# The second phase's last layer norm scaled on ScalarE, with the four engines' order of a turn rewritten

## The diff under test

Before, DVE scales the last layer norm: four `tensor_scalar` instructions (subtract the mean, multiply by 1/std). After, GpSimd makes two more small tiles (mean times 1/std, and its negative), and ACT scales with four `activation` instructions, with that negative as bias and 1/std as scale. The order of the pieces in the turn of all four engines is rewritten; the first batch's turn, which stands outside the bodies, is unchanged.

```diff
@@ -365,6 +365,7 @@
         squared.act_body(Batch(LASTB, 1))
+        squared.act_norm2(Batch(LASTB, 1))
@@ -488,7 +489,6 @@
         squared.dve_stats2(last_b)
-        squared.dve_norm2(last_b)
         squared.dve_out(last_b)
@@ -1393,46 +1394,44 @@
     def pe_body(b, begun=False):
 
         n, more = b.next(), b.number + 1 < NB
+        if more:
+            pe_qkv(n, 0)
         if not begun:
             pe_scores(b, 0)
         if more:
-            pe_qkv(n, 0)
             pe_qkv(n, 1)
-        pe_fq(b, 1)
-        if more:
-            pe_qkv(n, 2)
         pe_expert(b, 0, 0)
         pe_scores(b, 1)
         if not begun:
             pe_state(b, 0)
         if more:
+            pe_qkv(n, 2)
             pe_qkv(n, 3)
+            pe_y1T(n)
+        pe_fq(b, 1)
+        pe_expert(b, 0, 1)
         pe_fq(b, 2)
         pe_values(b, 0)
-        if more:
-            pe_y1T(n)
-        pe_expert(b, 0, 1)
-        pe_state(b, 1)
+        pe_values(b, 1)
         pe_scores(b, 2)
         pe_expert(b, 1, 0)
-        pe_values(b, 1)
+        pe_fq(b, 3)
+        pe_state(b, 1)
         if more:
             pe_logits(n)
-        pe_fq(b, 3)
-        pe_values(b, 2)
         pe_scores(b, 3)
         pe_expert(b, 1, 1)
+        pe_state(b, 2)
         pe_wT(b)
-        if more:
-            pe_rank(n)
-        pe_state(b, 2)
+        pe_values(b, 2)
+        if more:
+            pe_turn_qk(n, 0)
         if b.number + 2 < NB:
             pe_xT(n.next())
         if more:
-            pe_turn_qk(n, 0)
+            pe_rank(n)
+            pe_turn_qk(n, 1)
         pe_values(b, 3)
-        if more:
-            pe_turn_qk(n, 1)
         pe_bias(b)
         pe_out(b)
 
@@ -1522,39 +1521,47 @@
         act.wait_ge(s["ym"].sem, s["ym"].by(b.prev()))
         nc.scalar.activation(wT[:], src[0:TT * E, 0:P], ACT.Copy).then_inc(s["wT"].sem, 1)
 
-    def act_body(b, begun=False):
-
-        n, more = b.next(), b.number + 1 < NB
+    def act_norm2(b):
+        act.wait_ge(s["nb2"].sem, s["nb2"].by(b))
+        act.wait_ge(s["zg"].sem, s["zg"].by(b.prev()))
+        for c in range(TT):
+            nc.scalar.activation(z[:, c, :], ysum[:, c, :], ACT.Identity, bias=nb2[:, c:c + 1], scale=rstd2[:, c:c + 1]).then_inc(s["z2"].sem, 1)
+
+    def act_body(b, before=True, begun=False):
+
+        n, p, more = b.next(), b.prev(), b.number + 1 < NB
         if not begun:
             act_square(b, 0)
+        act_square(b, 1)
+        if more:
+            act_square_qk(n)
+            act_y1T(n)
         act_fqT(b, 1)
-        act_square(b, 1)
-        if more:
-            act_square_qk(n)
+        if more:
+            act_rsqrt(n)
+        act_fqT(b, 2)
         act_zT(b, 0)
-        act_fqT(b, 2)
-        if more:
-            act_rsqrt(n)
-            act_y1T(n)
+        act_zT(b, 1)
         act_square(b, 2)
         act_fqT(b, 3)
+        if before:
+            act_norm2(p)
+        if more:
+            act_gate(n)
+        act_square(b, 3)
         if more:
             act_vm(n, 0)
             act_vm(n, 2)
-        act_zT(b, 1)
-        if more:
-            act_gate(n)
+            act_double(n)
+        act_wT(b)
+        if more:
+            act_qm(n)
         act_zT(b, 2)
-        act_square(b, 3)
-        act_wT(b)
-        if more:
-            act_double(n)
-            act_qm(n)
         act_zT(b, 3)
+        if more:
+            act_kT(n)
         if b.number + 2 < NB:
             act_xT(n.next())
-        if more:
-            act_kT(n)
 
     def pool_mask(b, c, zero):
 
@@ -1607,6 +1614,10 @@
         nc.gpsimd.tensor_tensor(rstd2[:], mv2[:, :, 1], lneps[:, 0:TT], ALU.add).then_inc(s["veps2"].sem, 1)
         pool.wait_ge(s["veps2"].sem, s["veps2"].by(b))
         nc.gpsimd.tensor_tensor(rstd2[:], rstd2[:], mhalf[:, 0:TT], ALU.pow).then_inc(s["rstd2"].sem, 1)
+        pool.wait_ge(s["rstd2"].sem, s["rstd2"].by(b))
+        nc.gpsimd.tensor_tensor(mr2[:], mv2[:, :, 0], rstd2[:], ALU.mult).then_inc(s["mr2"].sem, 1)
+        pool.wait_ge(s["mr2"].sem, s["mr2"].by(b))
+        nc.gpsimd.tensor_scalar(nb2[:], mr2[:], -1.0, 0.0, ALU.mult, ALU.add).then_inc(s["nb2"].sem, 1)
 
     def pool_gain(b):
         pool.wait_ge(s["z2"].sem, s["z2"].by(b))
@@ -1618,20 +1629,19 @@
         n, p = b.next(), b.prev()
         if not begun:
             pool_mask(b, 0, zero)
-        if more:
-            pool_xxn(n)
         if before:
             pool_rstd2(p)
         pool_mask(b, 1, zero)
         if more:
-            pool_res(n)
             pool_newton(n)
+            pool_cos(n)
         pool_mask(b, 2, zero)
-        if more:
-            pool_cos(n)
         if before:
             pool_gain(p)
         pool_mask(b, 3, zero)
+        if more:
+            pool_xxn(n)
+            pool_res(n)
 
     def pool_zero():
         for i in two:
@@ -1776,15 +1786,9 @@
         for c in range(TT):
             nc.vector.bn_stats(stats2[:, c, :], ysum[:, c, :]).then_inc(s["stats2"].sem, 1)
         dve.wait_ge(s["stats2"].sem, s["stats2"].by(b))
-        dve.sem_inc(alone, 1)
+        dve.wait_ge(s["mr2"].sem, s["mr2"].by(b.prev()))
         for c in range(TT):
             nc.vector.bn_aggr(mv2[:, c, :], stats2[:, c, :]).then_inc(s["mv2"].sem, 1)
-
-    def dve_norm2(b):
-        dve.wait_ge(s["rstd2"].sem, s["rstd2"].by(b))
-        dve.wait_ge(s["zg"].sem, s["zg"].by(b.prev()))
-        for c in range(TT):
-            nc.vector.tensor_scalar(z[:, c, :], ysum[:, c, :], mv2[:, c, 0:1], rstd2[:, c:c + 1], ALU.subtract, ALU.mult).then_inc(s["z2"].sem, 1)
 
     def dve_residual(b):
 
@@ -1805,45 +1809,44 @@
         n, p = b.next(), b.prev()
         if before:
             dve_ym(p)
-            dve_residual(p)
-        dve_fq(b, 2)
-        if before:
-            dve_stats2(p)
-        if more:
-            dve_qkv(n, 0)
-            dve_qkv(n, 1)
         if not begun:
             dve_fk(b, 1)
         if more:
+            dve_qkv(n, 0)
+        if before:
+            dve_residual(p)
+            dve_stats2(p)
+        dve_fq(b, 2)
+        if more:
+            dve_qkv(n, 1)
+        dve_expert(b, 0, 0)
+        dve_state(b, 0)
+        if more:
             dve_qkv(n, 2)
-        dve_expert(b, 0, 0)
+            dve_qkv(n, 3)
+        dve_fk(b, 2)
+        if more:
+            dve_ms(n)
         dve_fq(b, 3)
-        if more:
-            dve_qkv(n, 3)
-        if before:
-            dve_norm2(p)
-        dve_state(b, 0)
-        if more:
-            dve_ms(n)
-        dve_fk(b, 2)
         dve_expert(b, 0, 1)
         if more:
             dve_qn(n)
+            dve_swap(n)
+        dve_expert(b, 1, 0)
+        if more:
+            dve_gate(n)
         dve_state(b, 1)
-        dve_expert(b, 1, 0)
-        if more:
-            dve_swap(n)
-            dve_gate(n)
+        if more:
             dve_rope(n)
             dve_gate_sum(n)
+        dve_expert(b, 1, 1)
+        dve_state(b, 2)
         if before:
             dve_out(p)
-        dve_state(b, 2)
-        dve_expert(b, 1, 1)
-        if more:
-            dve_fq(n, 1)
+        if more:
             dve_fk(n, 0)
             dve_rank(n)
+            dve_fq(n, 1)
 
     phase = Phase()
     phase.signals = [*s.values(), zeroed, *stored]
```

More of the change, by code:

```diff
@@ L1185, in squared_attention_and_experts @@
     stats2, mv2, rstd2 = sb("stats2", [P, TT, 6]), sb("mv2", [P, TT, 2]), sb("rstd2", [P, TT])
+    mr2, nb2 = sb("mr2", [P, TT]), sb("nb2", [P, TT])
     RING, B_ST = [bank[0], bank[2], bank[4], bank[3]], bank[5]
@@ L1201, in squared_attention_and_experts @@
         pick=1, best=1, oh=1, ohb=1, loc=1, keep=1, w=1, carry=1, wT=1, acc=TT * E, ym=1,
-        stats2=TT, mv2=TT, veps2=1, rstd2=1, z2=TT, zg=1, zo=1, outs=1).items()}
+        stats2=TT, mv2=TT, veps2=1, rstd2=1, mr2=1, nb2=1, z2=TT, zg=1, zo=1, outs=1).items()}
     def added(c, e):
@@ L1523, in act_wT @@
         nc.scalar.activation(wT[:], src[0:TT * E, 0:P], ACT.Copy).then_inc(s["wT"].sem, 1)
-    def act_body(b, begun=False):
-        n, more = b.next(), b.number + 1 < NB
+    def act_norm2(b):
[5 more added lines that the diff above has]
+        n, p, more = b.next(), b.prev(), b.number + 1 < NB
         if not begun:
             act_square(b, 0)
-        act_fqT(b, 1)
         act_square(b, 1)
@@ L1533, in act_body @@
             act_square_qk(n)
-        act_zT(b, 0)
-        act_fqT(b, 2)
+            act_y1T(n)
+        act_fqT(b, 1)
         if more:
             act_rsqrt(n)
-            act_y1T(n)
+        act_fqT(b, 2)
+        act_zT(b, 0)
+        act_zT(b, 1)
         act_square(b, 2)
         act_fqT(b, 3)
+        if before:
[3 more added lines that the diff above has]
+        act_square(b, 3)
         if more:
@@ L1543, in act_body @@
             act_vm(n, 2)
-        act_zT(b, 1)
-        if more:
-            act_gate(n)
-        act_zT(b, 2)
-        act_square(b, 3)
+            act_double(n)
         act_wT(b)
         if more:
-            act_double(n)
             act_qm(n)
```

(34 more changed lines are left out.)

## The computation

```python
x  = L0_attn_x                      # (16, 512, 128) float32
xn = layernorm(x)
# squared attention: 16 heads of 8, causal, pattern = square(scores / 8)
attn = xn + z @ Wo.T                # q and k: bias, rms norm, rotary
# softmax attention across the 16 rows, then layer norm (ln1) -> y1
# experts: 8, top 1 gate, capacity 1024; y1 + moe(y1), then layer norm:
mu = mean(s, -1); v = mean((s - mu) ** 2, -1)      # s = y1 + moe(y1)
y2 = (s - mu) * rsqrt(v + 1e-5) * ln2_g + ln2_b
return x + attn + y2
```

## Baseline

| what | value |
|---|---|
| median of 3 runs | 733.08 us (732.5 to 739.49) |
| the profiled execution: its time | 739.01 us |
| the profiled execution: its span | 737.3 us |
| mean granted TensorE clock | 0.969 of full speed |
| PE busy | 672.9 us (91%) |
| DVE busy | 610.7 us (83%) |
| POOL (GpSimd) busy | 485.7 us (66%) |
| ACT busy | 420.0 us (57%) |
| chain that ended last, by engine | PE 85%, issue 6%, DVE 5%, POOL 1%, ACT 1% |

### One profiled run, no edit

How to read it: one execution, slowest core, us unless ns; L and a number is a source line. 1 busy time by engine, 2 the same in 40 slices (tenths; PEclk the granted TensorE clock), 3 DMA queues, 4 the chain that set the end, 5 groups by cost and what they waited for, 6 DMA issues and landing times.

```text
span 737.3 us, 24200 instructions
## 1 busy us (share of the span) xinstructions
PE 672.9 (91%) x9048; PEld 423.8 (57%) x9048; DVE 610.7 (83%) x1640; ACT 420.0 (57%) x929; POOL 485.7 (66%) x626
## 2 busy tenths in 40 slices
PE   3697888988898999999999999999999999999994
PEld 2375566767565555656656555656656555655552
DVE  2576676854588999999999999999999999999983
ACT  3666777742554466655656466655656465655541
POOL 5346666765562768685776868685776868676752
PEclk9999899999997999999999999999999999999997
DMA  5566566560301020202202020201202020200001
GB/s 151 166 167 165 156 179 179 143 158 20 97 2 44 3 59 2 60 6 55 59 2 59 3 59 3 59 9 53 57 4 60 2 59 2 60 17 16 16 3 30
DMA packets 49508, 45.01 MB, mean 61 GB/s; under 512 B 3920, under 2 KB 36720, under 8 KB 49392
## 3 DMA queue, kind: packets, MB, share of 16 engines
q1 hardware_dynamic: 48768, 41.96, 20.9%
q10 hardware_dynamic: 624, 1.51, 0.7%
HBM read 22.48 MB, written 12.58 MB: 48 GB/s over the span
## 4 chain that ended last, share of the span: by engine, by line
PE 85%; issue 6%; DVE 5%; POOL 1%; ACT 1%; POOLq 0%; DVEq 0%; ACTq 0%
PE bank L1383 14%; PE bank L1283 9%; PE bank L1336 8%; PE bank L1264 7%; PE bank L1311 6%; PE bank L1295 3%; PE bank L769 3%; PE bank L793 3%; PE bank L1345 2%; PE bank L1390 2%; PE bank L804 2%; PE bank L781 2%; PE bank L1271 2%; PE bank L1298 2%; PE bank L1331 2%
## 5 line engine op out<-in xcount | busy, mean ns | idle before, releaser
L1565 POOL TENSOR_SCALAR_AFFINE_SELECT pat<-pat 128x512 f32<-128x512 f32 x256 | 207.2, 845 | 124.7 <-ACT pat L1491 119.9
L1491 ACT ACTIVATE pat<-bank 128x512 f32<-128x512 f32 x256 | 132.2, 603 | 88.3 <-PE bank L1283 87.1
L1383 PE MATMUL bank<-mexp,y1T 128*128 128x512 f32 x256 | 127.4, 612 | 2.2 <-DVE acc L1765 2.0
L1765 DVE SCALAR_TENSOR_TENSOR acc<-bank,w,acc 128x128 f32<-128x128 f32 x448 | 121.3, 337 | 0.2
L1383 PEld LDWEIGHTS bank<-mexp,y1T 128*128 128x128 f32 x256 | 43.5, 189 | 67.1 <-issue 37.8
L1283 PE MATMUL bank<-qm,b_kT 32*32 32x384 f32 (+3 forms) x2048 | 72.7, 444 | 2.1 <-ACT b_kT L1482 2.1
L1336 PE MATMUL bank<-pat,vm 128*32 128x128 f32 x2048 | 69.7, 277 | 0.0
L1502 ACT ACTIVATE fqT<-bank 128x512 f32<-128x512 f32 x96 | 36.8, 439 | 54.5 <-PE bank L1295 54.5
L1589 POOL TENSOR_TENSOR t<-qn,rope 128x256 f32<-128x256 f32 x64 | 59.1, 952 | 2.5 <-DVE qn L1662 2.5
L1336 PEld LDWEIGHTS bank<-pat,vm 128*32 128x32 f32 x2048 | 53.8, 110 | 10.6 <-issue 10.5
L1311 PEld LDWEIGHTS bank<-qkv,fk 128*128 128x128 f32 x384 | 47.2, 192 | 21.9 <-issue 21.9
(11 more groups left out here) (151 smaller groups left out, 1451.3 us busy)
## 6 DMA issues: line engine op xcount, KB each, us to landing
xs<-x_dram SPq DMA_DIRECT2D x16, 256.0 KB
xn_scratch<-xn SPq DMA_DIRECT2D x16, 256.0 KB
kTm<-kT SPq DMA_DIRECT2D x64, 64.0 KB, 3.7
pT<-pTc SPq DMA_DIRECT2D x64, 64.0 KB, 2.4
y_scratch<-y SPq DMA_DIRECT2D x16, 256.0 KB
b_xn<-xn_scratch SPq DMA_DIRECT2D x16, 256.0 KB, 4.2
b_xs<-x_dram SPq DMA_DIRECT2D x16, 256.0 KB, 4.1
b_y<-y_scratch SPq DMA_DIRECT2D x16, 256.0 KB, 3.2
```

Source lines behind the costliest of these rows:

```text
L1383: nc.tensor.matmul(to[:], y1T[b.parity][:, c * P:(c + 1) * P], mexp[:, half * 512:(half + 1) * 512], start=True, stop=True)\
L1491: nc.scalar.activation(pat[c % 2][:, g * GA:(g + 1) * GA, :].rearrange("p j q -> p (j q)"), src[:], ACT.Square, scale=1.0 / DA).then_inc(s ...
L1565: nc.gpsimd.affine_select(out=heads, in_=heads, compare_op=ALU.is_ge, fill=zero, base=0, pattern=[[0, GA], [1, P]], channel_multiplier=-1) ...
L1765: nc.vector.scalar_tensor_tensor(out=acc[e % 2][:, c, :], in0=src[:, k * D:(k + 1) * D], scalar=w[b.parity][:, c, e:e + 1], in1=prior, op0 ...
```

## Timing with the edit

The edit cost 0.64% of the run time.

Over 15 runs each the kernel took 739.72 us (median, 732.56 to 754.33) against 732.73 us (729.96 to 743.09) for the kernel before; the ratio is 1.0064, with a 95% interval of 1.0035 to 1.0093. The ratio leaves out disturbed runs, so it is smaller than the ratio of the medians. By it the change costs about 4.7 us (0.0064 x 732.7), where 14 us of gain had been predicted.

The account below looks back on a forecast made before the run. PE was taken to set the second phase's pace, with about 1.5 us of a 33 us turn lost to a late DVE. Winning 1.0 us in each of 14 turns gave 733 - 14 = 719 us, range 703 to 737.

Parts of the forecast that it names:

- DVE loses 2.9 us a turn: In the second phase, four 775 ns instructions leave DVE, 2.9 us a turn, taking it from 31.2 to about 28.4 us.
- ACT's four take 310 ns each, GpSimd's two at most 0.3 us: ACT gains four instructions of about 310 ns, 1.2 us; POOL two of at most 0.3 us each; both have room.
- PE waits 1.5 us a turn for a late DVE: Each turn, PE's expert-product weight load waits some 1.0 us for DVE's sums, the attention's matmul 0.5 us for DVE's state.
- Two thirds of it goes, 1.0 us a turn: From 1.5 us of waits a turn, 1.0 us goes, DVE's pieces being spread more evenly; 14 turns give 14 us.
- The clock gives nothing back, as it is 1.00: In the second phase the granted clock is 1.00, so nothing is gained from the clock.
- On the other side, ACT's scaling comes too late: ACT's in-order scaling waits for GpSimd's chain; new wait of 0.7 us a turn gives 743 us; over 1% slower: 0.14.

## Review

### Why the prediction was wrong

**The main cause.** The new order puts DVE's reading of the state of chunk 1 behind the gate of the next batch. The gate waits 1.1 us for the logits and takes 3.4 us, and TensorE then stands idle for 0.87 us a turn. That takes the place of nearly all that the lighter VectorE had freed: undisturbed turns are 32.96 us, against 33.04 to 33.18 before. With that one piece moved ahead of the gate, and nothing else, the kernel takes 725.5 us, a ratio of 0.989 to the kernel before, where the change as made has 1.006; undisturbed turns are 32.23 to 32.31 us.

**The second cause.** The rest, which turns a very small gain into a loss of 0.6%, lies in TensorE's clock. In the profiled execution it fell to half six times in turns 2 to 13, where before it fell in none of them, and this costs 7.4 us. It shows in the runs as well: the mean granted clock is 0.967 over the 11 compared runs, against 0.980 over 19 runs of the kernel before, which ran beside the experiments and not beside the change. The rewritten order goes with it, and not the norm: with the norm on ACT and the old lists the clock was 0.981 (9 runs), with the new lists and the norm on VectorE 0.966 (4 runs). Four drops came behind the new idle time, two behind light pieces in a row. With the state ahead of the gate the first kind had gone; with the light pieces of TensorE spread as well, none was left in the steady turns, the clock was 0.979 and the time 722.0 us (ratio 0.986, 4 runs).

Point by point:

- *DVE loses 2.9 us a turn.* Half right. The four instructions went, but DVE's busy time fell by 1.7 us only, from 31.2 to 29.5. Among others the gate's pick now takes 1206 ns instead of 650 and the output sum 1108 instead of 798; some groups got shorter, as the gate's one-hot (`oh`), 328 instead of 976.
- *ACT's four take 310 ns each, GpSimd's two at most 0.3 us.* ACT's took 487 ns each and, as they overlap a little, 6.6 us in four turns, 1.65 us a turn and not 1.2; GpSimd's about 0.2 us each. Neither was late in the changed kernel. The copy of the profile that served as the measure has no tile as bias or scale. The Trainium skill, "ScalarE: Activation LUTs", section "What ACT_TABLE_LOAD costs", gives 186 ns plus 0.833 ns per element, and about 93 ns more for each of the two tiles: for 128 elements some 479 ns, as an estimate from that page, and the trace agrees with its 487.
- *PE waits 1.5 us a turn for a late DVE.* This is the first failed step: the mechanism was there, the size was too large. It added 1.0 us that a weight load waited for sums to 0.5 us that a matmul waited for the state. Weight loads run beside matmuls, and the matmuls of that expert product stood idle only 0.6 us in four turns, 0.15 us each. But idle time says too little, as the ends of matmuls are modelled. The starts in the trace before say more:

```profile
PE bank L1383 <- DVE acc L1765: 0.6, 4, 0.2
```
```profile
416.97 1.12 PE L1383 MATMUL bank<-mexp,y1T 128*128 128x512 f32 x2
418.25 1.13 PE L1383 MATMUL bank<-mexp,y1T 128*128 128x512 f32 x2 [0.16 <-DVE acc L1765]
419.31 0.42 PE L1327 MATMUL bank<-fqT,state 128*32 128x128 f32 x8
...
425.49 1.98 PE L1383 MATMUL bank<-mexp,y1T 128*128 128x512 f32 x4
427.31 0.27 PE L1378 MATMUL bank<-pack_early,w 128*32 128x128 f32 x1
...
429.36 0.60 PE L1271 MATMUL bank<-pack_early,qr 128*128 128x128 f32 x4
430.46 0.43 PE L1327 MATMUL bank<-fqT,state 128*32 128x128 f32 x8 [0.49 <-DVE state L1711]
```

The expert product (L1383) that DVE holds up takes 2.34 us to the next piece's start, the next expert product 1.82; the four matmuls ahead of the late state (L1271, which turn queries and keys) take 1.10 us, and four alike later in the turn, from 432.26 to 432.82 us, 0.56. So some 1.1 us of a turn was DVE being late. The runs bear that size out: with the state ahead of the gate, undisturbed turns are 0.7 to 0.95 us shorter than before, and with TensorE's light pieces spread as well the shortest is 32.04 us, 1.0 to 1.1 shorter. The gain of 1.0 us a turn that was forecast was thus nearly all there was to win, and within reach.

- *Two thirds of it goes, 1.0 us a turn.* The second failed step, and the one that decided the outcome: the gain was 0.1 to 0.2 us a turn. The forecast took the new order to spread DVE's pieces well; instead it brought a wait of its own, the one at the state, where by the same count of starts TensorE loses 1.0 us a turn (2.85 us from the fourth expert product to the next piece, against 1.83). The lists were in the diff. Following the state of chunk 1 through them would have shown a gate, with an input that comes late, between the piece that fills the bank and the piece that needs it read.
- *The clock gives nothing back, as it is 1.00.* True as said of the kernel before, but the sum put nothing for a clock that could fall. With the new order it fell six times in the steady turns of the profiled execution, 7.4 us.
- *On the other side, ACT's scaling comes too late.* This was not the mechanism of the changed kernel. It is one of the old order: with the norm on ACT alone and no list rewritten, the scores of chunk 3 lose 1.4 us a turn to a late ACT, turns take 33.36 us and the kernel 736.2 us. Nor is the new order good by itself: with the norm left on VectorE it takes 741.8 us. Of the kernels run, only those with both, and with the state ahead of the gate, were faster than before; the state ahead of the gate with the norm left on VectorE was not run.

What stays open: which light row drops the clock. State product, logits and scores in one row went ahead of drops in the changed kernel (2), with the state ahead of the gate (3) and in the new order with the norm on VectorE (2), but in most turns the same row passed at full clock; scores, state product and logits in one row, ahead of the third expert product, did not drop it in 12 turns. These are counts of one profiled execution each. That the spread row is behind the higher clock rests on four runs and one profile. Why the gate's pick and the output sum take longer was not tried.

### What to carry to other kernels

When work is taken off an engine that is not the last limit, ask which piece of each list now stands in front of a piece that the limiting engine waits for: here a state read in 0.3 us, put behind a 3.4 us gate, cost TensorE 1.0 us a turn, about what it had lost to the busier VectorE before. Take what a wait costs from the starts: the held piece to the next one, against the same piece undisturbed. Here that gave 1.1 us a turn, where the matmuls' idle time gave 0.65 and the wait of the weight load, added to that for the state, 1.5. And after reordering TensorE, look at the granted clock in short windows, as the mean of the two profiled executions moves only from 0.969 to 0.961.

### What the runs showed of the hardware

TensorE's clock can fall with no idle time ahead of it. From 451.8 to 455.4 us in the changed kernel PE is busy for 3.60 of 3.60 us at clock 1.00, from 452.2 us on with matmuls that move 32 or 8 columns or use a 32 x 32 part of the array, and from 455.5 us on the clock is 0.50, the lower of its two levels. The Trainium skill, in "TensorE: Matmul & The Clock Gate", section "What's actually happening", says that a monitor sets the clock by how busy the array has recently been. The profile's busy share did not foretell this fall, as it stood at 100% ahead of it. The Trainium skill, same page, section "HAM oscillation — how this bites in real kernels", ties the bite in real kernels to gaps between matmuls; four of the six drops here stood behind a gap, of only 0.87 to 0.95 us and with light pieces behind it, and two behind none.

A wait inside a row of matmuls can cost more than the idle time that the profile shows for it. With the norm on ACT in the old order the scores of chunk 3 were cut in two by 0.41 us of idle time and took 2.47 us in place of 1.05.
